# Delta rule: compact state, product with w and q per head on 32-row tiles

## Time and profile before

| what | us |
|---|---|
| median of 3 runs | 1966.95 (1957.85 to 1967.74) |
| the profiled execution, its own time | 1966.73 |
| its span | 1965.0 |
| TensorE matmuls busy | 1172.6 (60%) |
| VectorE busy | 1307.0 (67%) |
| ScalarE busy | 677.4 (34%) |
| L802 product with w and q, matmuls busy | 107.2 (480 records, mean 395 ns) |
| L870 u plus product with w, VectorE | 50.2 (120, mean 418 ns) |
| L877 state out of PSUM and masked, VectorE | 47.2 (120, mean 421 ns) |

### The profile page before, as it was taken

The page is one execution under the profiler, slowest core; times in us unless marked ns, Lnnn a source line. Parts: engine busy times, 40 slices in busy tenths (PEclk is TensorE's granted clock), DMA queues, the critical chain, the costliest instruction groups (busy, mean ns, idle before and its releaser), DMA issues. The chain is left out here.

```text
span 1965.0 us, 44920 instructions
## 1 busy us (share of the span) xinstructions
PE 1172.6 (60%) x15815; PEld 944.5 (48%) x15815; DVE 1307.0 (67%) x3205; ACT 677.4 (34%) x1459; POOL 997.4 (51%) x1187
## 2 busy tenths in 40 slices
PE   5777730450016788852433443679999747777785
PEld 4555520340005677741323332569999714444453
DVE  5778738879952343437796787935555568888884
ACT  4545420230001222211211210035555326766686
POOL 5575648608800000004352342678888587888851
PEclk8767655795555656655565565979999868888898
DMA  5232479575138363025110003012222111111100
GB/s 161 91 137 88 149 110 216 110 147 139 32 87 201 90 149 84 20 69 151 37 49 22 22 22 117 1 49 71 71 71 71 50 38 26 35 36 40 34 21 22
DMA packets 284963, 153.94 MB, mean 78 GB/s; under 512 B 171776, under 2 KB 250624, under 8 KB 284656
## 3 DMA queue, kind: packets, MB, share of 16 engines
q1 hardware_dynamic: 246512, 119.15, 24.1%
q0 software_dynamic: 8416, 17.25, 3.4%
q10 hardware_dynamic: 29856, 15.18, 3.3%
HBM read 91.16 MB, written 60.36 MB: 77 GB/s over the span
## 5 line engine op out<-in xcount | busy, mean ns | idle before, releaser
L1351 DVE TENSOR_TENSOR ex_hid<-ex_hp,ex_b 128x512 f32<-128x512 f32 x135 | 93.4, 692 | 97.8 <-PE ex_hp L1401 97.4
L1500 POOL DMA_INDIRECT tl_yk<-scratch_ys,slots x128 | 133.7, 1045 | 36.1 <-issue 35.2
L981 POOL MEMSET ao_mhalf<- 128x16 f32 x1 | 0.1, 116 | 296.0 <-POOLq L672 296.0
L1328 POOL DMA_INDIRECT ex_xin<-scratch_c,row_of x135 | 131.7, 976 | 33.1 <-issue 32.4
L1401 PE MATMUL ex_hp<-ex_xT,ex_w1s 128*128 128x128 f32 x1080 | 145.3, 278 | 4.7 <-POOL ex_w1s L1335 4.2
L1410 PE MATMUL ex_yp<-ex_w,ex_hT 128*128 x1080 | 144.5, 277 | 0.7 <-ACT ex_hT L1378 0.6
L1401 PEld LDWEIGHTS ex_hp<-ex_xT,ex_w1s 128*128 128x128 f32 x1080 | 133.9, 195 | 5.2 <-issue 5.2
L1410 PEld LDWEIGHTS ex_yp<-ex_w,ex_hT 128*128 128x128 f32 x1080 | 132.0, 193 | 1.8 <-issue 1.1
L1378 ACT ACTIVATE ex_hT<-ex_hid 128x512 f32<-128x512 f32 x135 | 85.2, 631 | 132.2 <-DVE ex_hid L1351 126.5
L760 PE MATMUL dr_UP<-dr_vb,dr_tT 32*32 32x32 f32 x2048 | 43.9, 231 | 142.9 <-DMA dr_kb<-scratch_kb 136.2
L664 PE MATMUL fi_F<-fi_toep,fi_vst 128*128 128x192 f32 x256 | 50.8, 345 | 127.6 <-DVEq L607 95.7
(11 more groups left out here) (323 smaller groups left out, 3646.4 us busy)
## 6 DMA issues: line engine op xcount, KB each, us to landing
fi_toep<-in_fir_pad SPq DMA_DIRECT2D x32, 384.0 KB, 3.6
scratch_ys<-ex_ys SPq DMA_DIRECT2D x135, 64.0 KB
fi_vwin<-scratch_v SPq DMA_DIRECT2D x16, 512.0 KB, 11.3
scratch_v<-di_vt SPq DMA_DIRECT2D x16, 256.0 KB, 2.2
scratch_vb<-di_vb SPq DMA_DIRECT2D x16, 256.0 KB, 2.0
scratch_k<-di_kt SPq DMA_DIRECT2D x16, 256.0 KB, 2.4
scratch_kb<-di_kb SPq DMA_DIRECT2D x16, 256.0 KB, 2.8
scratch_qT<-di_kq SPq DMA_DIRECT2D x16, 256.0 KB, 3.2
```

Of the source, the lines that this page charges most:

```text
L1328: pool.indirect_dma_start(out=xin[j % DEEP][:, :], out_offset=None, in_=tokens, in_offset=bass.IndirectOffsetOnAxis(ap=res["row_of"][:, j: ...
L1351: dve.tensor_tensor(hid[i % 2][:, :, :], h_ps[i % 2][:, :, :], by_channel, ALU.add).then_inc(hid_ready, 1)
L1500: pool.indirect_dma_start(out=yk[b % 2][:, n, t, :], out_offset=None, in_=scr["ys"], in_offset=bass.IndirectOffsetOnAxis(ap=res["slots"][: ...
```

```diff
-        S = sb("S", [D, GB, D])
-        diag = sb("diag", [D, D])
-        WQ, SP_ = ([pb(f"{n}{k}", [P, 512]) for k in range(PAIRS)] for n in ("WQ", "SP"))
-        O = [pb(f"O{m}", [P, GB, D]) for m in range(2)]
+        S = sb("S", [D, GB, DH])
+        zero = sb("zero", [CH, D])
+        WQ = pb("WQ", [P, H, 512])
+        SP_ = pb("SP", [P, 512])
+        O = pb("O", [P, GB, D])
...
-        def half(n):
-            return 2 * CH * (n % 2)
+        def half(k):
+            return 2 * CH * k
...
-                if b == 0 and tt >= 2:
-                    pe.wait_ge(o_ready, tt - 1)
+                if b == 0 and tt:
+                    pe.wait_ge(o_ready, tt)
...
-                pe.wait_ge(s_ready, state(g, n - 1, k))
-                if n >= 3:
-                    pe.wait_ge(qs_ready, step(g, n - 2, k))
+                pe.wait_ge(s_ready, state(g, n - 1))
+                if n >= 2:
+                    pe.wait_ge(qs_ready, step(g, n - 1, k))
                 elif g:
                     pe.wait_ge(qs_ready, g * STEPS)
-                q = half(n)
+                q = half(k)
                 for b in range(PB * k, PB * (k + 1)):
-                    ins = pe.matmul(WQ[k][q:q + 2 * CH, (b % PB) * D:(b % PB + 1) * D], wq[m][b][:, n, :, :].rearrange("d x i -> d (x i)"), S[:, b, :], start=True, stop=True)
+                    for h in range(H):
+                        hd = slice(h * DH, (h + 1) * DH)
+                        ins = pe.matmul(WQ[q:q + 2 * CH, h, b * DH:(b + 1) * DH], wq[m][b][hd, n, :, :].rearrange("d x i -> d (x i)"), S[hd, b, :], start=True, stop=True)
...
-                        ins = pe.matmul(SP_[k][hd, (b % PB) * DH:(b % PB + 1) * DH], kk[m][b][r, t, hd], us[m][r, b, t, hd],
-                                        start=(n == 0 and b % PB == 0), stop=False, skip_group_check=True)
-                ins.then_inc(s_done, 1)
+                        ins = pe.matmul(SP_[hd, b * DH:(b + 1) * DH], kk[m][b][r, t, hd], us[m][r, b, t, hd],
+                                        start=(n == 0 and b == 0), stop=False, skip_group_check=True)
+                if k == PAIRS - 1:
+                    ins.then_inc(s_done, 1)
...
+                    if tt:
+                        attend(tt - 1, c)
                     if n < CPS - 1:
                         for k in range(PAIRS):
                             add_state(g, n, k)
                     else:
                         pe.wait_ge(ua_ready, (g + 1) * STEPS)
-                    if tt:
-                        attend(tt - 1, c)
...
-                            u = us[m][r, PB * k:PB * (k + 1), t, :]
-                            dve.tensor_tensor(u, two(WQ[k][q:q + CH, 0:PB * D]), u, ALU.add).then_inc(ua_ready, 1)
+                            u = us[m][r, PB * k:PB * (k + 1), t, :].rearrange("p b (h d) -> p h b d", h=H)
+                            ws = WQ[half(k):half(k) + CH, :, PB * k * DH:PB * (k + 1) * DH].rearrange("p h (b d) -> p h b d", d=DH)
+                            dve.tensor_tensor(u, ws, u, ALU.add).then_inc(ua_ready, 1)
                     if n < CPS - 1:
-                        for k in range(PAIRS):
-                            dve.wait_ge(s_done, state(g, n, k))
-
-                            held = SP_[k][:, 0:PB * DH].rearrange("p (b d) -> p b d", b=PB).unsqueeze(2).to_broadcast([D, PB, H, DH])
-                            mask = diag[:, :].rearrange("p (h d) -> p h d", h=H).unsqueeze(1).to_broadcast([D, PB, H, DH])
-                            dve.tensor_tensor(S[:, PB * k:PB * (k + 1), :].rearrange("p b (h d) -> p b h d", h=H), held, mask, ALU.mult).then_inc(s_ready, 1)
+                        dve.wait_ge(s_done, state(g, n))
+                        dve.tensor_copy(flat(S[:, :, :]), SP_[:, 0:GB * DH]).then_inc(s_ready, 1)
...
-                act_e.activation(qs[tt % 2][r, PB * k:PB * (k + 1), :], WQ[k][q + CH:q + 2 * CH, 0:PB * D].rearrange("p (b d) -> p b d", b=PB),
-                                 ACT.Copy).then_inc(qs_ready, 1)
+                act_e.activation(qs[tt % 2][r, PB * k:PB * (k + 1), :].rearrange("p b (h d) -> p h b d", h=H),
+                                 WQ[q + CH:q + 2 * CH, :, PB * k * DH:PB * (k + 1) * DH].rearrange("p h (b d) -> p h b d", d=DH), ACT.Copy).then_inc(qs_ready, 1)
```

More of the change, by code:

```diff
@@ L705, in step, with state @@
             return g * STEPS + (n - 1) * PAIRS + k + 1
-        def state(g, n, k):
-            return g * STEPS + n * PAIRS + k + 1
+        def state(g, n):
+            return g * (CPS - 1) + n + 1
         def rows(c):
             return slice(c * CH, (c + 1) * CH)
-        def half(n):
-            return 2 * CH * (n % 2)
+        def half(k):
+            return 2 * CH * k
         @block.sync
@@ L742, in _ @@
         def _(pool):
[L743 to L747, removed]
+            pool.memset(zero[:, :], 0.0).then_inc(consts, 1)
         @block.tensor
@@ L787, in attend @@
                     for c in range(CPT):
-                        ins = pe.matmul(O[tt % 2][rows(c), b, hd], aT[m][b][rows(c), h * TPS + t, :], us[m][rows(c), b, t, hd], start=True, stop=True)
+                        ins = pe.matmul(O[rows(c), b, hd], aT[m][b][rows(c), h * TPS + t, :], us[m][rows(c), b, t, hd], start=True, stop=True)
                 if b == GB - 1:
@@ L810, in add_state @@
                     if g:
-                        pe.wait_ge(s_ready, g * STEPS)
+                        pe.wait_ge(s_ready, g * (CPS - 1))
                 else:
@@ L851, in _ @@
         def _(dve):
-            dve.wait_ge(consts, 1 + H)
             def output(tt):
@@ L857, in output @@
                 dve.wait_ge(stored[tt % 2], 16 * (tt // 2))
-                dve.tensor_tensor(oo[tt % 2][:, :, :], O[tt % 2][:, :, :], qs[tt % 2][:, :, :], ALU.add).then_inc(o_ready, 1)
+                dve.tensor_tensor(oo[tt % 2][:, :, :], O[:, :, :], qs[tt % 2][:, :, :], ALU.add).then_inc(o_ready, 1)
             for g in range(TURNS):
@@ L863, in _ @@
                     t, c = n // CPT, n % CPT
-                    r, q = rows(c), half(n)
-                    two = lambda ap: ap.rearrange("p (b d) -> p b d", b=PB)
+                    r = rows(c)
                     if n:
@@ L897, in through @@
             def through(g, n, k):
-                tt, r, q = TPS * g + n // CPT, rows(n % CPT), half(n)
+                tt, r, q = TPS * g + n // CPT, rows(n % CPT), half(k)
                 if tt >= 2:
@@ L901, in through @@
                 act_e.wait_ge(ws_done, step(g, n, k))
-                act_e.activation(qs[tt % 2][r, PB * k:PB * (k + 1), :], WQ[k][q + CH:q + 2 * CH, 0:PB * D].rearrange("p (b d) -> p b d", b=PB),
-                                 ACT.Copy).then_inc(qs_ready, 1)
-            act_e.wait_ge(consts, 1 + H)
+                act_e.activation(qs[tt % 2][r, PB * k:PB * (k + 1), :].rearrange("p b (h d) -> p h b d", h=H),
+                                 WQ[q + CH:q + 2 * CH, :, PB * k * DH:PB * (k + 1) * DH].rearrange("p h (b d) -> p h b d", d=DH), ACT.Copy).then_inc(qs_ready, 1)
+            act_e.wait_ge(consts, 1)
             for b in range(GB):
@@ L918, in _ @@
                             act_e.wait_ge(o_ready, tt - 1)
-                        act_e.activation(qs[0][rows(0), :, :], diag[0:CH, :].unsqueeze(1).to_broadcast([CH, GB, D]), ACT.Copy, scale=0.0)
+                        act_e.activation(qs[0][rows(0), :, :], zero[:, :].unsqueeze(1).to_broadcast([CH, GB, D]), ACT.Copy, scale=0.0)
                     if c == CPT - 1 and g + 1 < TURNS:
```

## The result

The changed kernel takes 1988.85 us (median of 4 runs, 1986.02 to 1990.21), the kernel before, run beside it, 1964.81 us: a ratio of 1.0126, 95% interval 1.0094 to 1.0157, or 24 us slower. The profiled execution's span grows from 1965.0 to 1988.2 us.

The account below looks back on a forecast made before the run. TensorE was taken to wait for its instructions in the recurrence's first three turns: 12 to 26 us more there, about 8 us back in the last turn, summed to about 11 us slower, 1978 us, range 1925 to 2002.

Parts of the forecast that it names:

- The first three turns: Delta rule's recurrence while TensorE also prepares the next turn: 2,160 more records, 210 to 224 us instead of 198.
- the price of a packet: Time per instruction packet (254 records) in the recurrence's first three turns: taken as 3.65 to 3.9 us.
- The last turn: End of the recurrence, far fewer records: a step of 2.75 us instead of 3.26, 15 steps giving back about 8 us.
- moving the attention product only fills a wait: In the recurrence's step, putting the attention product ahead of the state update was given no gain or loss of its own.
- The other side: Stalls are latency a shorter product hides: first three turns' steps fall from 4.4 to about 3.26 us; about 1900 us; faster 0.27.

## Why the prediction was right

**The outcome and its cause.** The forecast was 1978 us, slower by about 11 us, in a range of 1925 to 2002; measured were 1988.85 against 1964.81 us, ratio 1.0126. The direction and the cause were right; the loss, 24 us, is more than twice the forecast one and lies inside the range because that was wide. The reason given, that TensorE is short of instructions in the first three turns and the split product adds 48 records to each step, is the cause that the runs bear out. With one large matmul in place of each 16 small ones for u, some 2,850 recorded instructions fewer in the first three turns and TensorE working 10.6 us longer, the kernel took 1950.8 us (ratio 0.9932), and these turns 193.1 instead of 229.8 us. With everything of the change but the split product and the compact state it took 1954.87 us (0.9955). The ratio of the whole change to that is 1.0126 / 0.9955 = 1.017: the split product with its compact state costs some 34 us, although its matmuls take 0.84 us a step instead of 1.97. In the profiled executions 28 us of that lie in the first three turns (229.8 against 201.7 us).

**How the trace shows it.** Stalls before TensorE instructions with no engine to wait for come some 254 records apart, whatever instruction is next: in a step of 272 records each stall came 18 to 20 records earlier than the last, in the new step of 320 records some 65 earlier. Each of the 57 stalls in the changed kernel's first three turns ended 1.13 to 1.62 us after an instruction packet had landed. TensorE's matmuls waited 92 us there instead of 33, while its busy time fell from 164.6 to 137.8 us; together that is the growth from 198.4 to 229.8 us. The instruction queue moved 49 packets in these turns before and 58 after. The stalls do not follow TensorE's clock: from 780 to 788 us the kernel before was granted 1.00, and they came 3.64 and 3.66 us apart; in the changed kernel, at 0.50, they came 3.77 us apart in a stretch without loads. The Trainium skill says in "Advanced Engine Details and Errata", section ISA Cache, that a cache line for instructions holds 16 KB, 256 instructions; 14,693 records over 58 packets is 253 a packet, which agrees.

**The first three turns, mis-sized.** The prediction put 57.5 packets there, and 58 were moved. It took 3.65 to 3.9 us for each, from stalls 3.64 and 3.66 us apart in a stretch with few loads (DMA share 0.13), and so 12 to 26 us more; it was 3.96 us a packet and 31.4 us more, so the price of a packet is the term that was too small. The prediction also read the 4.04 us a packet of the kernel before as TensorE waiting for its instructions. That held for about half of the packets only (26 pauses over 0.3 us for 49 packets); between the others TensorE was busy. That 4.05 and 3.96 us are so close is luck: per packet there is less work and more waiting. The loads are what makes a packet dearer: from 704 to 744 us, under the loads of the next turn, the stalls came every 4.39 us, from 744 to 782 us, without loads, every 3.77. With the loads of the last two turns cut to one row each, TensorE got through 1,424 instead of 1,195 matmul records between 704 and 745 us, with the same program and clock, and the kernel took 1980.2 us.

**The last turn, right in size but for another reason.** The prediction gave 8 us back there, from a shorter product limited by its packets; 6.2 us came back (53.8 to 47.65 us). But the rest of the change, the attention product ahead of the state update and the pairs in two halves, brings the last turn to 47.45 us with the old product. The split product adds nothing to that: its step takes 2.48 us where nothing stalls, 2.77 with the old product in halves, but with 192 records a step the waits for instructions return (6.5 us in the turn against 1.5) and take the difference. The step of the prediction that failed is thus "moving the attention product only fills a wait"; the two halves had no term at all. In the kernel before, the next product began at 834.49 us, as the attention product ended, although the first pair's state was out at 834.1; with the new order it began 0.05 us after the state was out. By these lines the order is worth about 0.3 of the 0.5 us by which a step became shorter, and the rest is put down to the shorter product (1.45 instead of 1.97 us). The two were not run apart.

**The other side.** About 1900 us was the time if the stalls were a latency that a shorter product hides. A shorter step did not shorten the first three turns: 201.7 us with the old number of records and a quicker last turn, 229.8 us with the whole change.

**Not settled.** With u and w of the next turn reduced to one matmul each, the old step came to 1898.06 us and the new to 1915.39 us (one run each). At equal clock and equal loads the new step was ahead (25.45 against 30.76 us for the first 8 steps), but with the old step TensorE was granted 2.4 GHz in parts of the first three turns and throughout the last (35.40 us against 47.64, 12.2 of the 17 us), with the new one 1.2 GHz throughout. Whether the small matmuls are why the clock stayed down was not tried. The clock does not explain the measured loss: the first three turns took 198.4 us at a mean granted clock of 0.61 with the kernel before and 201.7 us at 0.50 with all but the split product. Nor is it explained why the change without the split product came out 9 us faster when only 3.1 us of that lie in the recurrence.

## What to carry to other kernels

In unrolled code count TensorE's instructions, not only their time: a float32 matmul left four records here (two weight loads, two matmuls), and at about 4 us for 254 records one instruction cost 15 to 16 ns, on tiles of 32x32 too. Before splitting a matmul into tiles, look for stalls without a releaser and see whether they move by a fixed number of records; where they do, as here, a shorter chain may be worth nothing until the stream is shorter. Measure the parts of such a change apart: here the kernel with the new order and placement alone was 9 us faster, which the split product hid under its 34.

## What the runs showed of the hardware

- Delivery of instructions to TensorE held up the program at 3.64 to 4.39 us for some 254 records, the longer time under other DMA loads (4.39 us at a share of 0.74 against 3.77 at 0.06). A packet of 16 KB took 0.87 to 2.06 us; it set out a median of 1.40 us after TensorE had gone on from the last stall, and TensorE went on again 1.13 to 1.62 us after it had landed.
- Four products of 128x64 weights with 128 columns took 1.97 us where all wrote to the same 64 PSUM partitions and 1.45 us where two of them wrote to the other 64 (and the banks were shared out otherwise), at the same granted clock of 0.50. Split into 16 of 32 rows, with the pairs in the two halves as well, they took 0.84 us, 1.7 times less than 1.45. The Trainium skill gives "Up to 4×" for a dimension of at most 32 in "TensorEngine Tiling (Array Packing)", section Theoretical Speedup; the measured gain stays below that.
- The same last turn of the old step took 53.83 us at a granted clock of 0.51 and 35.40 us at 1.00. In the latter case the clock had risen at 717 us; from 682 to 712 us, still at 0.50, TensorE had been busy without a pause (30.00 of 30.00 us). With the new step, busy 62.14 of 64.56 us on small tiles, it did not rise.
